# Vision tower on one core: patch product with the pixels stationary, weight folding in other places, dispatch weights applied behind the down products

## The edit

The pixels come in six loads, three on SyncE's queue and three on ScalarE's. The turned pixels are placed in token order and are the stationary operand of the patch product, which writes h tile by tile into one bank; class token and bias come from one small product. The first layer norm reads that bank. The foldings stand at other places of TensorE's program, some `keep_clock` calls are new, longer or shorter, and the slice logits of the first tile come ahead of the token products. In the experts the hidden rows go to the down product unweighted, one bank for each expert; ScalarE copies it, one dispatch matmul for each expert spreads the weights over both token halves, VectorE multiplies, GpSimd sums, and TensorE turns the sum. The two dispatch weights come from a tanh of half the second gate's distance. The store is split over two queues.

```diff
-    NORM_FILL, SLICES_FILL, SOFTMAX_FILL = (6, 5, 6, 6), (6, 6, 6, 0), (8, 0, 0, 0, 8, 4)
+    NORM_FILL, SLICES_FILL, SOFTMAX_FILL = (4, 8, 8, 13), (6, 6, 6, 0), (8, 0, 0, 0, 8, 4)
...
+        EXPERT_COLS = (slice(0, NT // 2 * R), slice(NT // 2 * R, T))
+        EW = [c.stop - c.start for c in EXPERT_COLS]
...
+        DISPATCHED = {5: (0,), 6: (1, 2), 7: (3,), 8: (4, 5), 9: (6,), 10: (7, 8), 11: (9,), 12: (10,), 13: (11,), 14: (12,), 15: (13,)}
+        GATED = min(DISPATCHED) - 1
 # SyncE (the other three loads are issued by ScalarE)
             for c in range(C):
-                for b0 in range(0, B, B // 4):
-                    sp.dma_start(xin[b0 * HP:(b0 + B // 4) * HP, c, :], xv[c, b0:b0 + B // 4]).then_inc(s[f"x_in{c}"], 16)
+                sp.dma_start(xin[0:P // 2, c, :], xv[c, 0:B // 2]).then_inc(s[f"x_in{c}"], 16)
+            sp.wait_ge(s["x_in2"], 2 * 16)
+            sp.wait_ge(s["const"], CONSTS)
...
 # ScalarE
-            for j in range(HP):
-                nc.scalar.activation(
-                    hT0[:, 0:T].rearrange("p (b n) -> p b n", n=N)[:, :, 1 + j::HP],
-                    bank[2][0:D, j * B * HP:(j + 1) * B * HP].rearrange("p (b a) -> p b a", a=HP),
-                    ACT.Identity, bias=tokb[:, 0:1]).then_inc(s["tok_sb"], 1)
...
-                tables(ACT.Exp)
+                tables(ACT.Silu if k == 3 else ACT.Exp)
...
-            nc.scalar.activation(ge[:, :, :], gd[:, :, :], ACT.Exp).then_inc(s["g_exp"], 1)
-            tables(ACT.Silu)
...
+            def keep_product(e):
+                act.wait_ge(s["e_down"], e + 1)
+                if e >= PRODUCTS:
+                    act.wait_ge(s["e_w"], e - PRODUCTS + 1)
+                evac(product[:, e % PRODUCTS, 0:EW[0]], bank[6 + e % 2][:, 0:EW[0]]).then_inc(s["e_y"], 1)
+
+            for e in range(E):
+                if e == GATED + 1:
+                    act.wait_ge(s["d_ps"], 1)
+                    evac(dispT[:, 0:EW[0]], bank[4][:, 0:EW[0]]).then_inc(s["d_sb"], 1)
+                silu_step(2 * e)
+                if e == 1:
+                    act.wait_ge(s["g_sub"], 1)
+                    nc.scalar.activation(gth[:, :], gr2[:, :], ACT.Tanh, scale=0.5).then_inc(s["g_exp"], 1)
+                if e >= 2:
+                    keep_product(e - 2)
+                silu_step(2 * e + 1)
...
 # GpSimd
+            for e in range(1, E - 1):
+                pool.wait_ge(s["e_w"], e + 1)
+                if e >= 2:
+                    pool.wait_ge(s["e_acc"], e - 1)
+                before = share[:, 0, 0:EW[0]] if e == 1 else total[:, 0:EW[0]]
+                nc.gpsimd.tensor_tensor(total[:, 0:EW[0]], before, share[:, e % SHARES, 0:EW[0]], ALU.add).then_inc(s["e_acc"], 1)
...
 # VectorE, first layer norm and experts
+                if k == 0:
+                    src = bank[3][:, 0:NT * D].rearrange("p (t d) -> p t d", t=NT)
+                    dve.wait_ge(s["tok_ps"], NCH)
...
-            def weighted(n):
-                dve.wait_ge(s["e_hid"], n + 1)
-                dve.wait_ge(s["db_ps"], n + 1)
-                if n >= WEIGHTEDS:
-                    dve.wait_ge(s["e_out"], (n - WEIGHTEDS) // 2 + 1)
-                nc.vector.tensor_tensor(hidw[:, n % WEIGHTEDS, :], hid[:, n % HIDS, :], bank[4 + n % 2][:, 0:HALF], ALU.mult).then_inc(s["e_w"], 1)
+            def weighted(e):
+                dve.wait_ge(s["e_y"], e + 1)
+                dve.wait_ge(s["db_ps"], e + 1)
+                if e >= SHARES:
+                    dve.wait_ge(s["e_acc"], max(e - SHARES, 1))
+                nc.vector.tensor_tensor(share[:, e % SHARES, 0:EW[0]], product[:, e % PRODUCTS, 0:EW[0]], bank[4 + e % 2][:, 0:EW[0]],
+                                        ALU.mult).then_inc(s["e_w"], 1)
+
+            for e in range(3, E):
+                for n in (2 * e, 2 * e + 1):
+                    hidden(n)
+                for d in DISPATCHED.get(e, ()):
+                    weighted(d)
+            for e in (E - 2, E - 1):
+                weighted(e)
...
 # TensorE
-            keep_clock(3, 5)
+            mm_(bank[3][:, 0:NT * D], rowkind[:, :], rowbias[:, :].unsqueeze(1).to_broadcast([2, NT, D]), True, False).then_inc(s["tok_bias"], 1)
+            keep_clock(7, 3)
...
-                    mm_(bank[2][0:D, :], tokwT[:, k - 1, :], pixT[:, (k - 1) % 2, :], k == 1, k == NCH).then_inc(s["tok_ps"], 1)
+                    for t in range(NT):
+                        for a in range(halves[t]):
+                            last = mm_(bank[3][slot_rows(a), t * D:(t + 1) * D], half_tile(pixT[:, (k - 1) % 2, :], t, a), tokwT[:, k - 1, :],
+                                       False, k == NCH and t == NT - 1 - a)
+                    last.then_inc(s["tok_ps"], 1)
             fold_first()
-            for t in range(NT):
-                last = turned(bank[3], hT0, t)
-            last.then_inc(s["htm_ps"], 1)
-            fold_second()
             layernorm(0)
-            fold_out()
... # keys, values, queries
+            keep_clock(7, 3)
+            fold_logits()
             pe.wait_ge(s["k_sm"], 1)
... # the softmaxed keys are turned, then multiplied with the values
-            fold_logits()
+            fold_second()
+            fold_out()
+            keep_clock(4, 2)
             pe.wait_ge(s["bn_st"], NT)
             pe.wait_ge(s["q_scaled"], 1)
...
             layernorm(1)
+            keep_clock(2, 4)
...
+            for e in range(E):
+                up(2 * e)
+                if e >= 2:
+                    down(e - 2)
+                up(2 * e + 1)
+                if e == GATED:
+                    dispatch_turned()
+                for d in DISPATCHED.get(e, ()):
+                    dispatch(d)
+            for e in (E - 2, E - 1):
+                down(e)
+                dispatch(e)
+            pe.wait_ge(s["e_hid"], 2 * E)
+            pe.wait_ge(s["e_acc"], E - 2)
+            sums(total, True, False)
+            pe.wait_ge(s["e_w"], E)
+            sums(share[:, (E - 1) % SHARES, :], False, True).then_inc(s["e_fin"], 1)
```

More of the change, by code:

```diff
@@ L89, in vit_tower_kernel @@
         tokw = region[0:D, XIN + PIX:XIN + PIX + C * PATCH * PATCH]
[L90 to L94, removed]
+        EXPERT_COLS = (slice(0, NT // 2 * R), slice(NT // 2 * R, T))
+        EW = [c.stop - c.start for c in EXPERT_COLS]
+        EWP = EW[0] + SL - HW + 1
+        SILUS, HIDS, PRODUCTS, SHARES = 4, 6, 6, 3
+        share = region[:, 0:SHARES * EWP].rearrange("p (a n) -> p a n", a=SHARES)
+        product = region[:, SHARES * EWP:(SHARES + PRODUCTS) * EWP].rearrange("p (a n) -> p a n", a=PRODUCTS)
+        silu, hid = (region[0:HID, (SHARES + PRODUCTS + o) * EWP:(SHARES + PRODUCTS + o + n) * EWP].rearrange("p (a n) -> p a n", a=n)
+                     for o, n in ((0, SILUS), (SILUS, HIDS)))
+        assert (SHARES + PRODUCTS + SILUS + HIDS) * EWP <= region.shape[1]
         zx = region[:, 0:2 * GH * H * S].rearrange("p (a i n) -> p a i n", a=2, i=GH)
-        tokb = sb("tokb", [D, 1])
-        cls = sb("cls", [D, 1])
+        rowkind = sb("rowkind", [2, P])
+        rowbias = sb("rowbias", [2, D])
         wk_a = sb("wk_a", [A, D])
@@ L305, in _, with placed, by_image @@
             ov = out.rearrange("b n d -> (b n) d")
[L306 to L308 removed]
+            sp.dma_start(slot_out(ov, 0), slot_in(0)).then_inc(s["stored"], 16)
             sp.dma_start(ov[(NT - 1) * R:T, :], xn[0:T - (NT - 1) * R, NT - 1, :]).then_inc(s["stored"], 16)
             sp.wait_ge(s["stored"], 48)
+        def placed(i):
+            return pixT[:, i, 0:T].rearrange("p (b n) -> p b n", n=N)[:, :, 1:N]
+        def by_image(ps):
+            return ps.rearrange("p (b n) -> p b n", n=N - 1)
         def reorder(k, engine, copy, done):
             c, ih = divmod(k, PATCH // IH)
[L315 removed]
+            engine.wait_ge(s[f"x_in{c}"], 2 * 16)
             if k >= 2:
@@ L326, in evac, with tables @@
                 return nc.scalar.activation(dst, src, ACT.Copy)
+            act.dma_start(xin[P // 2:P, 0, :], xv[0, B // 2:B]).then_inc(s["x_in0"], 16)
+            act.dma_start(rowbias[0:1, :], cls_tok.rearrange("a b d -> a (b d)")).then_inc(s["small_in"], 16)
+            act.dma_start(rowbias[1:2, :], row(tok_b)).then_inc(s["small_in"], 16)
+            for c in range(1, C):
+                act.dma_start(xin[P // 2:P, c, :], xv[c, B // 2:B]).then_inc(s[f"x_in{c}"], 16)
+            loads = [0]
+            def tables(function):
+                nc.scalar.activation(spare[:, loads[0]:loads[0] + 1], EPSC[0:1, 0:1], function)
+                loads[0] += 1
+            act.wait_ge(s["const"], EPS_MADE)
+            tables(ACT.Sqrt)
             act.wait_ge(s["tokwT_ps"], 1)
@@ L394, in folded_fourth, with keep_h @@
                     evac(voh[:, i::2, :], bank[5 + i][:, 0:HH * D].rearrange("p (k d) -> p k d", k=HH)).then_inc(s["vo_hi"], 1)
+            def keep_h():
+                act.wait_ge(s["ln_cen"], 1)
```

(158 more changed lines are left out.)

189 lines of the change are left out of this document (96 added, 93 removed).

## The computation

```python
h = einsum('bnk,ek->bne', patchify(x), W) + b          # 32 images x 16 patches, k = 768
h = concatenate([cls_tok, h], axis=1)                  # 17 tokens an image
# first attention, on layernorm(h)
q, k = x @ W_qk[0] + b_qk[0], x @ W_qk[1] + b_qk[1];  v = x @ W_v + b_v
lam = einsum('bnd,bne->bde', softmax(k, axis=1), v)
h = h + einsum('bnd,bde->bne', q, batchnorm(lam))
...                                                    # slice attention, causal attention
# experts, on layernorm(h)
dispatch = top2(softmax(x @ gate_w + gate_b))          # two weights a token, summing to 1
hidden = silu(einsum('bsd,edh->bseh', x, w1)) * einsum('bsd,edh->bseh', x, w2)
expert_out = einsum('bseh,eho->bseo', hidden, w3)
h = h + einsum('bseo,bse->bso', expert_out, dispatch)
```

## Where the time went without the edit

| | before |
|---|---|
| median of 3 runs | 206.16 us (203.32 to 208.74) |
| the profiled execution, its time | 203.23 us |
| the profiled execution, its span | 201.5 us |
| TensorE matmul busy | 170.1 us (84%) |
| VectorE busy | 114.6 us (57%) |
| ScalarE busy | 90.0 us (45%) |
| GpSimd busy | 54.9 us (27%) |
| mean granted TensorE clock | 0.936 |
| chain that ended last | TensorE 54%, VectorE 22%, GpSimd 8%, ScalarE 6% |

### Its profile

One profiled execution on the slowest core, in us unless ns is written; L12 is line 12 of the kernel. 1 busy time (PEld: TensorE's weight loads), 2 busy tenths in 40 slices (PEclk: granted clock), 3 DMA queues, 4 the chain that ended last, 5 costly groups with the idle time before them and its releaser, 6 DMA issues.

```text
span 201.5 us, 5748 instructions
## 1 busy us (share of the span) xinstructions
PE 170.1 (84%) x2364; PEld 132.1 (66%) x2364; DVE 114.6 (57%) x315; ACT 90.0 (45%) x192; POOL 54.9 (27%) x133
## 2 busy tenths in 40 slices
PE   6799973999768958899989896988755899999970
PEld 6734852688448847777868786877654887676630
DVE  0332546576756768658796755212376757778731
ACT  2242844303534766367767761114666324333310
POOL 6700007201038424233334412797600000000000
PEclk9999997575997999999999999999999599999998
DMA  3442019970000000000000000000000000000001
GB/s 95 160 152 46 14 24 197 207 122 3 2 0 0 5 3 0 3 3 0 7 3 3 5 3 3 0 3 5 0 0 3 0 0 2 0 3 0 0 3 28
DMA packets 9953, 5.58 MB, mean 28 GB/s; under 512 B 5254, under 2 KB 9350, under 8 KB 9928
## 3 DMA queue, kind: packets, MB, share of 16 engines
q1 hardware_dynamic: 9928, 5.22, 11.7%
HBM read 5.08 MB, written 0.14 MB: 26 GB/s over the span
## 4 chain that ended last, share of the span: by engine, by line
PE 54%; DVE 22%; POOL 8%; ACT 6%; issue 4%; DMA 2%; SPq 1%; ACTq 0%; DVEq 0%; POOLq 0%
PE bank L1054 46%; PE bank L1061 5%; DVE umax L921 4%; PE bank L1058 3%; DVE usum L927 2%; POOL w1l L656 2%; POOL w2l L656 2%; DMA region<-in_x_dram 2%; DVE smax L864 2%; DVE lstats L726 1%; DVE pT L906 1%; SPq L281 1%; POOL maskb L578 1%; POOL causal L578 1%; POOL rev L578 1%
## 5 line engine op out<-in xcount | busy, mean ns | idle before, releaser
L1054 PE MATMUL bank<-ident 128*128 128x128 f32 x182 | 29.1, 317 | 3.0 <-POOL ident L581 1.6
L1054 PEld LDWEIGHTS bank<-ident 128*128 128x128 f32 x182 | 26.2, 224 | 4.8 <-ACT vox L326 2.2
L552 ACT ACTIVATE region<-bank 128x272 f32<-128x272 f32 x32 | 12.6, 396 | 19.5 <-PE bank L1054 19.5
L670 POOL TENSOR_TENSOR etx<-etx,urec 128x272 f32<-128x272 f32 x16 | 10.4, 651 | 25.0 <-DVE urec L929 24.9
L1033 DVE TENSOR_TENSOR region<-region,bank 128x272 f32<-128x272 f32 x32 | 13.6, 433 | 4.8 <-PE bank L1054 4.6
L988 DVE TENSOR_TENSOR region<-region,bank 128x272 f32<-128x272 f32 x32 | 13.9, 434 | 3.4 <-ACT region L552 2.8
L462 ACT ACTIVATE region<-bank,imgmask 128x512 f32<-128x512 f32 (+1 forms) x17 | 11.5, 687 | 5.3 <-PE bank L1054 5.3
L927 DVE TENSOR_REDUCE usum<-fe 128x8 f32<-128x512 f32 x16 | 10.8, 677 | 5.1 <-ACT fe L482 5.1
L482 ACT ACTIVATE fe<-bank 128x512 f32<-128x512 f32 x16 | 9.5, 595 | 9.4 <-PE bank L1058 9.2
L921 DVE TENSOR_REDUCE umax<-bank 128x8 fp32r<-128x512 f32 x16 | 10.7, 669 | 4.5 <-PE bank L1054 4.5
L1054 PE MATMUL bank<-sn,region 64*64 64x64 f32 x512 | 11.8, 224 | 1.1 <-ACT fe L482 1.1
(11 more groups left out here) (248 smaller groups left out, 376.3 us busy)
## 6 DMA issues: line engine op xcount, KB each, us to landing
w<-in_L_ffn_w_dram SPq DMA_DIRECT2D x5, 512.0 KB, 8.0
region<-in_x_dram SPq DMA_DIRECT2D x12, 128.0 KB
region<-in_L_tok_W_dram SPq DMA_DIRECT2D x1, 192.0 KB, 3.2
wfx_a<-in_L_ffn_W_fx_dram SPq DMA_DIRECT2D x1, 128.0 KB
wx_a<-in_L_ffn_W_x_dram SPq DMA_DIRECT2D x1, 128.0 KB
wout<-in_L_ffn_W_out_dram SPq DMA_DIRECT2D x1, 128.0 KB, 2.4
out_dram<-xn SPq DMA_DIRECT2D x2, 63.8 KB
wv<-in_L_ffn_W_v_dram SPq DMA_DIRECT2D x2, 16.0 KB
```

The lines of the kernel that those rows point to most:

```text
L552: nc.scalar.activation(silu[:, n % SILUS, :], bank[n % 2][:, 0:HALF], ACT.Silu).then_inc(s["e_silu"], 1)
L670: nc.gpsimd.tensor_tensor(mine, mine, urec[:, t % 2, p, :].unsqueeze(2).unsqueeze(3).to_broadcast([128, H, 2, N]), ALU.mult).then_inc(s["u ...
L1054: return nc.tensor.matmul(o, l, r, start=start, stop=stop)
```

## A guess before measuring

Bound taken: TensorE's fixed order and, at each stage's start, a serial chain between engines. Terms together about 15 us, 6.5 of them in the experts, less 1 us allowance: 206.2 becomes 192.0 us, range 186.0 to 198.0.

## On the chip

The edit saved 5.5% of the run time.

The changed kernel takes 194.07 us (median of 4 runs, 191.92 to 195.21) against 205.27 us for the kernel before on the same chips: ratio 0.945, 95% interval 0.930 to 0.960. The profiled execution took 193.83 us, its span is 192.1 us (201.5 before).

A forecast was written before the change was run, and what follows sets the result against it.

The forecast's parts named there:

- Statistics from PSUM behind the last product: Kernel start: VectorE reads patch products from PSUM, evacuations, turn back and copy go, statistics start near 18.5 to 19 us; 4.0 us.
- the allowance of 1 us for a slower product: Kernel start: 1 us set against the summed gains in case the pixel product became slower.
- Key products first, exponential in halves: Behind the first statistics: value folding moves behind the key products and the exponential is halved; 1.2 us.
- Logits folded in an earlier wait: TensorE work to 45 us: folding of the logits, which outlasts the normalisation chain, moves into an earlier wait; 1.0 us.
- fillers that hold the clock: TensorE work to 45 us: more filler matmuls hold the granted clock, 0.70 of full there, better; 1.5 us.
- slice logits first: TensorE work to 45 us: slice logits come ahead of the token products; 1.0 us.
- Experts' head, table load and some 3 us filled: Experts: table load (1.28 us) leaves the path, about 3 us before the steady run filled with products; 4.1 of 6.5 us.
- Sixteen dispatch matmuls fewer: Experts' steady run, 180 matmuls in 27.24 us, 0.15 us each: sixteen dispatch matmuls fewer give 2.4 us.
- The split store gives back what the last sum costs: Kernel end: the last sum costs one more set of turned products, and the split store gives that back.

## Looking back

### Why the prediction was right

The forecast was 192.0 us (186 to 198), faster; measured 194.07, a gain of 11.2 us where 14 were summed. In the main the mechanism held: shorter chains at the start of two stages. The main cause is two separate gains. Ahead of the slice attention 5.2 us are gained, about half of them by the first layer norm, whose statistics start 3.5 us earlier: with the statistics alone put back behind the weight folding, and the idle time that this opens on TensorE filled by matmuls that nobody reads, the kernel took 197.0 us, 2.9 more. With that idle time of 2.39 us left open it took 203.0 us, as long as the kernel before, whose TensorE was idle there for only 0.72 us. In the experts 5.55 us come mainly from a head without a table load: with the load alone put back that stage took 3.3 us more. With the whole stage as before it took 42.9 us again and the kernel 199.2 us (median; one run of four took 195.3).

The nearness of 194 to 192 is in part luck. Of the forecast's terms, 3.5 us for a better held clock and earlier logits gave 1.0, 2.4 us for fewer dispatch matmuls are not seen in the time of an expert, and the end of the kernel, forecast as even, lost 1.2; the range of 12 us took that in. Where the clock fell also differed between runs: in three other traces with the same work ahead of the slice attention its first slice maximum came at 45.0, 47.4 and 48.5 us, where the changed kernel's profiled run has 48.9 and the kernel before 54.4.

- *Statistics from PSUM behind the last product, 4.0 us.* Right, 3.5 us, though the 3.79 us that the forecast took as mostly folding were half folding (19.4 to 21.3 us) and half the last chunk's product. The products' part came out otherwise: pixels were to land earlier and did (ScalarE began the first chunk at 6.4 us, 7.8 before), but TensorE's order puts the bias rows' product and fillers ahead, so the first transposes start 1.1 us later. The small products, 0.84 us a chunk where the wide ones took 1.0, made that up; the allowance of 1 us for a slower product was not needed.
- *Key products first, exponential in halves, 1.2 us.* Right: from the first statistics to the softmaxed keys it is 8.8 us and not 9.85.
- *Logits folded in an earlier wait 1.0 us, fillers that hold the clock 1.5 us, slice logits first 1.0 us.* This step failed in the profiled run: all three gave 1.0 us together (softmaxed keys to first slice maximum, 21.5 us before, 20.5 after). The softmaxed keys are ready at 28.4 us and TensorE turns them at 29.6, since the folding stands ahead in its order; fillers hold the next products to 32.6 us. The clock falls all the same, from 29.8 to 36.6 us. In another trace of the same work, in which it did not fall there, that stretch took 17.2 us, 4.3 less than before. With the fillers as before the kernel took 194.0 us, and the layer norms lay 1.3 us closer: fillers were worth nothing where TensorE was already busy. The idle time that the kernel before did have here, 2.49 us ahead of the softmaxed keys' transposes with the clock at 0.50 from 32.5 to 39 us, is gone in the changed kernel, which folds the logits in it; what that alone is worth was not run. The early statistics, which the forecast priced as time on the chain alone, touch the clock only if a gap is left where they stood: late and with 2.39 us open they cost 6.0 us by the first slice maximum, late and filled 3.0.
- *Experts' head, table load and some 3 us filled: 4.1 us of 6.5.* Right in kind: the load's return costs 3.3 us; TensorE stands still for 2.06 us where the changed kernel has 0.46, and the rest goes with the clock, which falls to 0.50 there. The Trainium skill, page "ScalarE: Activation LUTs", section "What ACT_TABLE_LOAD costs", gives about 1283 ns for the load; the trace agrees with 1.28 us. The remaining 2.2 us fit the eight fillers that the kernel before ran from 162.1 to 164.1 us while it waited for the dispatch weights. The sixteen dispatch matmuls that went are a rival: at about 0.13 us from one matmul's start to the next they are some 2 us of TensorE's work too. Neither was tried by itself.
- *Sixteen dispatch matmuls fewer, 2.4 us.* Not seen in the steady run, where the forecast looked for it: an expert takes 2.06 us before (169.15 to 171.21) and 2.08 after (159.76 to 172.24 for six). The matmuls went, but of those that remain three fall on every two experts of this stretch, and the wider half grew from 272 to 306 columns (the down products of an expert 0.68 us before, 0.73 after). This is argued from the two traces; what the missing matmuls gave at the head and the tail of the stage stays open.
- *The split store gives back what the last sum costs.* Wrong sign: the end grew by 1.2 us, and with one queue it shrank by 0.75 us.

The Trainium skill, page "TensorE: Matmul & The Clock Gate", section "What's actually happening", says that TensorE is throttled unless activity releases it. The falls beside 2.39 us of idle time with the late statistics, and beside 2.49 and 1.98 us in the kernel before, agree. With the fillers as before TensorE was idle for 2.56 us from 4.95 us on and for 1.78 us from 43.5 us on, and the clock stayed at 1.00, so not every such gap brought a fall. The fall at 29.8 us does not follow from idleness: TensorE was busy for 5.74 of the 5.80 us ahead of it. Why it fell there, and not in another run of the same code, stays open.

### What to carry to other kernels

Ask of each wait that a change removes or opens whether TensorE is idle in it: in two runs here a gap of some 2 us cost more than its own length, since the clock was lower behind it (3.3 us for the gap of 2.06, 3.1 us beyond the delay by the first slice maximum for that of 2.39). When a change is put back to price it, look whether the edit opens a gap that the kernel before did not have. Put fillers into such gaps, and not where TensorE is busy; in a fixed order, work moved "into a wait" that ends before the work does delays what was waiting (here 1 us twice). Count what a steady run holds per period before pricing matmuls that go.

### What the runs showed of the hardware

- The clock fell to 0.50 at 29.8 us with TensorE busy throughout; in the trace of the kernel with the table load put back, the same code ran from 25 to 42 us at 1.00 and reached the second layer norm 3.6 us earlier (39.2 and not 42.8 us).
- Three stores of 136 KB in all took 5.7 us to the end of the span from two queues and 4.9 us from one, both counted from the end of the last sum; in the kernel before it was 4.5 us from one.
